# A fused attention and FFN kernel: tiles and weights are turned by TensorE through the identity in place of transposing DMA transfers

### What is the reference?

```python
xn = layernorm(x)
# s: attention without softmax, and an MLP
h1 = rmsnorm(xn) * scale1
q, k, v = split(h1 @ qkv_w.T);  q, k = exp(-0.5*q*q), exp(-0.5*k*k)
kv = einsum('bhnd,bhne->bhde', k, v)              # per head, over the whole sequence
attn = (q @ kv) / (q @ k.sum + 1e-6)
y = xn + gamma * (attn @ proj_w.T + proj_b)
s = y + gamma * (gelu(rmsnorm(y) @ conv1_w.T + conv1_b) @ conv2_w.T + conv2_b)   # hidden 2048
# FFN of the same xn; fq = blockwise FP4 quantize and dequantize (blocks of 16)
gate = fq(xn) @ fq(w_gate).T;  up = fq(xn) @ fq(w_up).T          # 1024 -> 2816
ffn = fq(silu(gate) * up) @ fq(w_down).T                          # 2816 -> 1024
out = x + s * silu(ffn)
```

### What does the change do?

All transposing DMA transfers are gone. For each turned tile TensorE does up to eight transposes of 128x128 through the identity into one PSUM bank, and ScalarE copies the bank to SBUF. This holds for xn, atz, xn2, h, and for the quantized weights and x, which are turned before they are stored to DRAM, so that they come back by plain transfers. The turns take their place in the units' order and share PSUM banks: conv1 has three banks for four, the third stage three pairs for four. Four x tiles for ten are quantized ahead of the third stage (28 for 22 in it), and the pace of the quantizer in the first stage is set a little lower.

```diff
-NXE = 10
-PA = (1260, 560, 1200)
+NXE = 4
+PA = (1160, 520, 1100)
...
-KX = 24
+KX = 20
...
+        if (what, *of) == ("k", 29, 0):
+            few, n = True, 0
+        bank = 3 + n % (2 if few else 5)
+        n += 1
...
-                y.dma_start_transpose(out=xn1T[:, t % 8, :, :], in_=xn1_of(t)[:]).then_inc(xn1T_in[t % 4], 16)
...
-                y.dma_start_transpose(out=atzT[:, t % 4, :, :], in_=atz[t % 2][:]).then_inc(atzT_in[t % 2], 16)
...
-                y.dma_start_transpose(out=xn2T[:, t % 4, :, :], in_=xn2[t % 4][:]).then_inc(xn2T_in[t % 4], 16)
...
-                y.dma_start_transpose(out=hqT[t % 2][:, c0 // P:(c0 + cw) // P, :], in_=hob[i % 3][:, 0:cw]).then_inc(hqT_in[t % 2][ci], 16)
...
-                y.dma_start_transpose(out=xqT[t % 3][:], in_=g["xq_h"][P * t:P * (t + 1), :]).then_inc(xqT_in[t % 3], 16)
+                y.dma_start(out=xqT[t % 3][:], in_=g["xq_h"][t]).then_inc(xqT_in[t % 3], 16)
...
-                y.dma_start_transpose(out=dst[:], in_=g[src][r0:r0 + nr, :]).then_inc(signal, 16)
+                y.dma_start(out=dst[:], in_=g[src][r0 // P:(r0 + nr) // P].rearrange("r p a b -> p r a b")).then_inc(signal, 16)
...
+                elif unit == "task_turn":
+                    k = of[0]
+                    w = TASKS[k][3]
+                    a.wait_ge(S["q_fl"], k + 1)
+                    a.copy(ob[k % 2][:, 0:w], turned(bank_of["task_turn", k][0], w)).then_inc(S["q_tr"], 1)
...
+            def h_copy(t, ci):
+                c0, cw, _ = CH[ci]
+                i = TURN["h", t, ci]
+                a.wait_ge(S["h_fl"], i + 1)
...
+                a.copy(hqT[t % 2][:, c0 // P:(c0 + cw) // P, :].rearrange("p a b -> p (a b)"), turned(6 + i % 2, cw)).then_inc(S["h_tr"], 1)
...
             for t in range(NT):
                 gate(t, 0)
+                if t >= 1:
+                    h_copy(t - 1, 1)
                 if t - 1 in XQ_AT:
                     magnitude(K0 + TURN["x", XQ_AT[t - 1], 0], D)
                 gate(t, 1)
+                if t >= 1:
+                    h_copy(t - 1, 2)
                 magnitude(K0 + TURN["h", t, 0], CH[0][1])
                 gate(t, 2)
+                if t - 1 in XQ_AT:
+                    xq_copy(XQ_AT[t - 1])
                 magnitude(K0 + TURN["h", t, 1], CH[1][1])
                 if t in XQ_AT:
                     x_normed(XQ_AT[t], K0 + TURN["x", XQ_AT[t], 0])
+                magnitude(K0 + TURN["h", t, 2], CH[2][1])
                 if t >= 1:
                     down_out(t - 1, 0, D, t)
-                magnitude(K0 + TURN["h", t, 2], CH[2][1])
+                h_copy(t, 0)
...
+            def turn(bi, free, src, done_signal, w=D):
+
+                name, n = free
+                pe.wait_ge(S[name], n)
+                tp = PS[:, 512 * bi:512 * (bi + 1)].bitcast(BF16)
+                for ic in range(w // P):
+                    done = pe.transpose(tp[:, P * ic:P * (ic + 1)], src[:, P * ic:P * (ic + 1)], ident[:])
+                done.then_inc(done_signal, 1)
...
-                b0 = 2 * (n % 4)
+                b0 = 2 * (n % 3)
...
-                if n >= 4:
-                    pe.wait_ge(*pair_free(n - 4))
+                if n >= 3:
+                    pe.wait_ge(*pair_free(n - 3))
...
             for t in range(NT):
                 for ci in range(3):
                     chunk("g", t, ci)
                     chunk("u", t, ci)
+                    if t >= 1 and ci < 2:
+                        h_turn("h", t - 1, ci + 1)
+                    if t - 1 in XQ_AT and ci == 2:
+                        h_turn("x", XQ_AT[t - 1], 0)
                 if t >= 1:
                     down(t - 1, ((0, 1),))
+                h_turn("h", t, 0)
+            h_turn("h", NT - 1, 1)
+            h_turn("h", NT - 1, 2)
             down(NT - 1, ((0,), (1,)))
```

More of the change, by code:

```diff
@@ L61, in before_in_slot @@
 def before_in_slot(k):
-    had = [j for j in range(max(k - 4, 0), k) if xslot(j) == xslot(k)]
+    had = [j for j in range(max(k - 6, 0), k) if xslot(j) == xslot(k)]
     return had[-1] if had else None
@@ L152, in __init__, with turn_task, store_tasks, steps @@
         self.held = []
+        self.turns = []
         self.pace = pace
+        self.ripe, self.turned = [], []
     def put(self, what, *of):
         self.units.append((what, *of))
-    def quant(self, ns):
-        self.put("quant", self.pace.take(ns))
+    def turn_task(self, k):
+        for j in [j for j, _ in self.ripe if j <= k]:
+            self.put("task_turn", j)
+            self.turned.append(j)
+        self.ripe = [r for r in self.ripe if r[0] > k]
+    def store_tasks(self):
+        for k in self.turned:
+            self.put("task_out", k)
+        self.turned = []
+    def steps(self, steps):
+        part = []
+        for what, k in steps:
+            if what == "out" and any(j <= k - 2 for j, _ in self.ripe):
+                self.put("quant", part)
+                part = []
+                self.turn_task(k - 2)
+            if what == "out" and any(j <= k - 2 for j in self.turned):
+                self.store_tasks()
+            part.append((what, k))
+            if what == "out":
+                self.ripe.append([k, 0])
+        self.put("quant", part)
+    def quant(self, ns):
+        self.store_tasks()
+        for r in self.ripe:
+            r[1] += 1
+        old = [k for k, age in self.ripe if age > 2]
+        if old:
+            self.turn_task(old[0])
+        self.steps(self.pace.take(ns))
     def group(self, what, *of):
@@ L164, in group @@
         self.held = []
+        for r in self.turns:
+            r[1] += 1
+        for t in [t for t, age in self.turns if age > 1]:
+            self.put("turn1", t)
+        self.turns = [r for r in self.turns if r[1] < 2]
         self.put(what, *of)
@@ L170, in turn, with drain @@
         self.put("norm1", t)
-        self.held.append(("turn1", t))
+        self.turns.append([t, 0])
+    def drain(self):
+        self.steps(self.pace.take(10 ** 9))
+        self.turn_task(len(TASKS))
+        self.store_tasks()
 def first_stage(pace):
@@ L255, in first_stage @@
             o.put("xx_norm", n - 4)
+        if n in (4, 6, 7):
+            o.put("atz_turn", (4, 6, 7).index(n))
         o.quant(PT[1])
@@ L260, in first_stage @@
             o.put("proj", n)
+            if n == 0:
+                o.put("atz_turn", 3)
             o.quant(PT[2])
@@ L264, in first_stage @@
             o.put("norm2", n)
-            o.put("turn2", n)
+        if n in (3, 4, 5, 7):
+            o.put("turn2", (3, 4, 5, 7).index(n))
         if n % 2 == 0 and n > 0:
@@ L272, in first_stage @@
         o.put("xx_in", t)
-    return o.units
+    return o
+TURNED = {"task_turn": "q_tr", "atz_turn": "atzT", "turn2": "xn2T"}
 def banks(units):
@@ L280, in banks @@
                      7: ("v_out", 8)}
-    n = nkv = 0
+    n = 0
+    few = False
     for what, *of in units:
-        if what not in ("flip", "k", "v", "q"):
+        if what not in ("flip", "k", "v", "q", "turn1", "task_turn", "atz_turn", "turn2"):
             continue
[L285 to L293, removed]
+        if (what, *of) == ("k", 29, 0):
+            few, n = True, 0
+        bank = 3 + n % (2 if few else 5)
+        n += 1
         use[(what, *of)] = (bank, free[bank])
-        if what == "flip":
+        if what in ("flip", "turn1"):
             free[bank] = ("xn1T_pe", of[0] + 1)
+        elif what in ("task_turn", "atz_turn", "turn2"):
+            free[bank] = (TURNED[what], of[0] + 1)
         elif what == "v":
@@ L303, in banks, with last_banks, second_stage @@
     return use, free
-def second_stage(pace):
-    o = Order(pace)
+def last_banks(units, bank_of):
+    free = "x2", 4
+    for what, *of in units:
+        if what in TURNED:
+            bank_of[(what, *of)] = (7, free)
+            free = TURNED[what], of[0] + 1
+    return free
+def second_stage(o):
+    o.units = []
     for s in range(NS):
@@ L310, in second_stage @@
         if last:
[L311 to L313 removed]
+            o.steps(o.pace.through("store", TASK["x", 1, 0]))
+            o.turn_task(TASK["x", 1, 0])
         t4 = 4 * (s + 1)
@@ L320, in second_stage @@
                 o.put("xx_norm", t4 + (oc - 2) // 2)
+            if not last and oc in (4, 6, 8, 10):
+                o.put("atz_turn", t4 + (oc - 4) // 2)
             o.quant(PC[0])
+            if last and oc == 5:
+                o.put("xqT", 0)
+                o.put("xqT", 1)
             if not last and oc in (1, 3, 5, 7):
@@ L334, in second_stage @@
                 o.put("block", *{1: ("g", 0), 3: ("u", 0), 6: ("g", 1), 9: ("g", 5), 11: ("u", 5)}[oc])
-        for j in range(0 if last else 3):
-            o.put("turn2", t4 + j)
         if last:
@@ L343, in second_stage @@
                     o.put("norm2", t4 + 3)
-                    o.put("turn2", t4 + 3)
+                if not last and (j, hh) in ((0, 0), (0, 1), (1, 0), (1, 1)):
+                    o.put("turn2", t4 + 2 * j + hh)
```

(134 more changed lines are left out.)

67 lines of the change are left out of this document (23 added, 44 removed).

### What does the profiler show before the change?

One profiled execution on the slowest core, in us unless ns is written; L12 is line 12 of the kernel. 1 busy time (PEld: TensorE's weight loads), 2 busy tenths in 40 slices (PEclk: granted clock), 3 DMA queues, 4 the chain that ended last, 5 costly groups with the idle time before them and its releaser, 6 DMA issues.

```text
span 1924.7 us, 29612 instructions; the slowest of 8 cores (1908.5 to 1924.7 us)
## 1 busy us (share of the span) xinstructions
PE 1852.5 (96%) x9142; PEld 874.8 (45%) x9142; DVE 1555.2 (81%) x1847; ACT 786.5 (41%) x991; POOL 511.5 (27%) x416
## 2 busy tenths in 40 slices
PE   6899998889999999999999999999999999999998
PEld 3444443334444444444444444444444444444443
DVE  5677886767878887978619998998998998999776
ACT  3678776755334334445312322322322323333221
POOL 3245555444134224226100111111111111111110
PEclk9999999989999999999999999999999999999999
DMA  9999987775655755656898533443443443343322
GB/s 296 220 233 244 254 245 197 205 176 159 170 150 156 158 164 145 170 150 142 170 181 176 120 96 91 120 102 88 117 106 103 98 119 90 103 118 102 92 75 68
DMA packets 367273, 287.17 MB, mean 149 GB/s; under 512 B 299024, under 2 KB 308240, under 8 KB 366096
## 3 DMA queue, kind: packets, MB, share of 16 engines
q1 hardware_dynamic: 367120, 285.29, 59.1%
HBM read 153.63 MB, written 59.24 MB: 111 GB/s over the span
## 4 chain that ended last, share of the span: by engine, by line
PE 71%; DMA 7%; SPq 6%; issue 6%; DVE 5%; POOL 3%; ACT 2%; DVEq 0%; ACTq 0%; POOLq 0%
PE PS L1511 30%; PE PS L1526 16%; PE PS L1491 9%; PE PS L1480 8%; PE PS L1464 5%; SPq L677 3%; DMA xa<-x 2%; PE PS L1354 1%; SPq L649 1%; DVE ob L980 1%; DVE q_am L950 1%; DMA phi_h<-pq 1%; PE PS L1410 1%; DMA gb<-projb 1%; DMA stg<-qkvT 1%
## 5 line engine op out<-in xcount | busy, mean ns | idle before, releaser
L1181 ACT ACTIVATE gam<-xf 128x1024 bf16<-128x1024 f32 (+1 forms) x196 | 197.9, 1009 | 439.7 <-DVE xf L966 439.7
L1511 PE MATMUL PS<-wg,xqT 128*128 128x512 bf16 (+1 forms) x1536 | 319.9, 361 | 2.0 <-DVE so L1082 2.0
L1511 PE MATMUL PS<-wu,xqT 128*128 128x512 bf16 (+1 forms) x1536 | 319.9, 361 | 0.0
L971 DVE SCALAR_TENSOR_TENSOR xf<-gam,xf 128x1024 f32<-128x1024 bf16 (+1 forms) x196 | 240.1, 1225 | 30.3 <-ACT gam L1181 29.4
L950 DVE TENSOR_REDUCE q_am<-xf 128x64 f32<-128x1024 f32 (+1 forms) x196 | 227.6, 1161 | 35.4 <-ACT xf L1185 10.2
L980 DVE SCALAR_TENSOR_TENSOR ob<-gam,q_sc 128x1024 bf16<-128x1024 bf16 (+1 forms) x196 | 239.6, 1222 | 1.1
L966 DVE SCALAR_TENSOR_TENSOR xf<-xf,q_rc 128x1024 f32<-128x1024 f32 (+1 forms) x196 | 236.9, 1208 | 1.2
L871 POOL TENSOR_TENSOR sd<-sd,sl 128x1024 f32<-128x1024 f32 x30 | 63.9, 2130 | 653.0 <-DVE ob L980 653.0
L976 DVE SCALAR_TENSOR_TENSOR gam<-gam,xf 128x1024 bf16<-128x1024 bf16 (+1 forms) x196 | 233.9, 1193 | 1.4
L1480 PE MATMUL PS<-xn2T,c1T_s 128*128 128x512 bf16 x1024 | 230.4, 379 | 1.0 <-ACT hdd L1289 0.9
L1526 PE MATMUL PS<-wdA,hqT 128*128 128x512 bf16 x1024 | 228.2, 381 | 3.3 <-DMA hqT<-ob 3.3
(11 more groups left out here) (95 smaller groups left out, 1939.2 us busy)
## 6 DMA issues: line engine op xcount, KB each, us to landing
xx<-x SPq DMA_DIRECT2D x32, 512.0 KB, 5.7
xf<-x SPq DMA_DIRECT2D x32, 512.0 KB, 4.8
xr<-x SPq DMA_DIRECT2D x32, 512.0 KB, 4.4
out<-xr SPq DMA_DIRECT2D x31, 512.0 KB, 5.4
xa<-x SPq DMA_DIRECT2D x30, 512.0 KB, 6.2
stg<-qkvT SPq DMA_DIRECT2D x24, 512.0 KB, 14.2
xf<-w_gate SPq DMA_DIRECT2D x22, 512.0 KB, 7.8
xf<-w_up SPq DMA_DIRECT2D x22, 512.0 KB, 5.9
```

Of the source, the lines that this page charges most:

```text
L971: v.scalar_tensor_tensor(y_, gam[k % 2][:, 0:w], FLOOR, y_, op.max, op.add).then_inc(S["q_sum"], 1)
L1181: a.activation(gam[k % 2][:, 0:w], xbuf(k)[:, 0:w], AF.Abs, scale=BIG).then_inc(S["q_abs"], 1)
L1511: done = pe.matmul(bank(b0 + j, GB[bi][1]), xqT[t % 3][:, ic, :], wts[bi][:, ic, :], start=(ic == 0), stop=(ic == 7))
```

### How long did it take before?

| | before |
|---|---|
| median of 3 runs | 1929.87 us |
| the profiled execution's own time | 1926.2 us |
| its span, slowest core | 1924.7 us |
| TensorE (PE) busy | 1852.5 us, 96% |
| VectorE (DVE) busy | 1555.2 us, 81% |
| ScalarE (ACT) busy | 786.5 us, 41% |
| GpSimd (POOL) busy | 511.5 us, 27% |
| DMA packets, those under 512 B | 367273, 299024 |
| DMA queue q1, share of 16 engines | 59.1% |
| mean granted clock of TensorE | 0.991 |

### What was expected?

The prediction took TensorE to bound the kernel: 1930 us, plus 128 for turns, plus 5 for new stalls, minus 25 of idle time given back, is 2038 us, with a range of 1995 to 2080 us.

### Faster or slower?

Run time went up by 8.6%.

The kernel with the change took 2094.17 and 2095.59 us, against 1926.76 to 1931.33 us before: a ratio of 1.0858 with a 95% interval of 1.0826 to 1.089, so 8.6% slower. Runs in which the cores of one die show a lower clock than the others are left out here and in all that follows. The forecast was slower, at 2038 us with a range of 1995 to 2080 us; the time lies above the range.

The account below looks back on a forecast made before the run.

Parts of the forecast that it names:

- The forecast's term for all turns: On TensorE, whole kernel: 2208 turns of 128x128 at 58 ns each inside a stream add 128 us.
- the 5 us allowed for new stalls: PSUM banks freed a little later by ScalarE from 200 to 400 us, and three pairs in the third stage: 5 us.
- the 25 us that it expected back: Less DMA traffic gives back 20 of 33.6 us of early TensorE idle time and 5 us elsewhere.
- 20 us of the idle time in the first stage: TensorE from 48 to 400 us: less DMA traffic gives back 20 of 33.6 us of idle time.
- The 5 us elsewhere: Outside the early idle time: less DMA traffic gives back 5 us.
- the small stalls: 5 us for later-freed PSUM banks and, in the third stage, three pairs leaving VectorE one chunk less of lag.
- The strongest way to end not slower: Lighter DMA removes 55 us idle, turns cost 119 us, clock gives 17 us: 1977 us, still past 2%.

### Why the direction was right and the size too small

The main cause is that the transposes were put on the one engine that had no room. In the kernel before TensorE was busy for 99% of the second and third stages (attention with the MLP, and the quantized FFN), and each 128x128 turn takes 55 ns of its stream; 2208 of them are 121 us of the 168 us by which the profiled span grew. In the third stage nothing else happened: 928 turns, 978.0 us for 928.0. With seven of every eight transposes left out and every copy, wait and bank kept, that stage went back to 937.5 us, which is 50 ns for each of the 804 turns left out. For the first two stages the turns' cost is a count times 55 ns; leaving turns out there gave back only 22.6 us for an estimated 62, as waits and a lower clock took up the room. The forecast's term for all turns, 58 ns and 128 us, was 7 us too high. The Trainium skill, "TensorE: Matmul & The Clock Gate", section "Wait — 56ns, not 53.3ns?", states a start-to-start time of 55.6 ns for matmuls of 128 columns at the full clock. The trace agrees: 0.44 us for eight, 55 ns each.

The step that failed is the 5 us allowed for new stalls. The forecast reasoned from ScalarE's share of 70% that PSUM banks would be freed "a little later"; for a wait of TensorE on the tile that it has to turn it had no term at all. These two stalls measured 62 us of span, clock loss included: with two edits that take no instruction away, a ring of four PSUM banks in the second stage and a later place for the first stage's turns, the kernel took 2031.7 us for 2094.2 and 2095.6. The forecast's sum, 2038 us, lies near that time: its turns were 7 us too high, and the 25 us that it expected back came to 26. Of the 168 us, 121 of turns and 62 of these stalls, less the 26, leave 11 us, of which 7 are more idle time in the second stage and 4 are not told apart. What was missed is that a turn by TensorE ties two engines' queues together at two points:

- Before, a late normalized tile delayed only a DMA transfer, and TensorE waited for a turned tile 4 times, 10.2 us in all. Now TensorE itself stands at the turn until ScalarE has made the tile: 27.6 us in 22 waits. With the turn two product groups later the first stage fell by 30.0 us, the total to between 2062.3 and 2065.9 us.
- All turns of the second stage shared one PSUM bank, so that each had to wait for ScalarE's copy of the one before, and ScalarE comes to the copy in its own order: 26.9 us in 16 waits of up to 4.2 us (17.8 for atz, 9.1 for xn2). After a wait of 4.21 us the granted clock stood at 0.50 for 4 us, and eight matmuls took 3.62 us for 1.89. With conv1 and the turns in one ring over the same banks the stage fell by 32.6 us, of which 22.5 us are idle time and the rest the clock (0.98 to 1.00). The Trainium skill, "Perfetto Trace Analysis", section "Optimizing Tensor Performance", asks that independent groups rotate through PSUM banks so that one group's evacuation overlaps the next group's matmuls; by that rule the single bank was the fault. The run with the ring agrees, with 610.2 us for 642.8.

Of the time that less DMA traffic was to give back, the larger part came and the smaller did not. The forecast expected 20 us of the idle time in the first stage (normalization, k, v and q) and 5 us elsewhere. As changed, the 20 us could not be seen in the total: the first stage grew by 32.1 us with 28 us of turns in it, as the new waits took the place of the old. With the turns in a later place it grew by 2.1 us in spite of 28 us of turns, so 26 us came back: idle time fell from 38.7 to 19.3 us, and the granted clock went from 0.97 to 0.98. Of the idle time 15.6 us had been waits for DMA: 10.2 us for turned tiles, which went away with the transposing transfers themselves, and 5.4 us for a plain transfer. That the lighter DMA queue (85% to 67% busy in that stage) gave the rest is argued and not isolated by a run; the quantizer's slower pace and the fewer x tiles quantized early changed with it. The 5 us elsewhere did not come: the third stage's idle time was 12.2 us before and 11.5 after. The second stage had no idle time to give back (4.3 us) and stayed 53.2 us longer with the ring, 42 of turns, 7 of more idle time and 4 not told apart.

Three bank pairs for four in the third stage were forecast as a part of the small stalls, and cost next to nothing: with one block of each turn left, three pairs and all 124 copies, the stage was 9.5 us over the one before, of which the transposes left in it are 6 to 7.

The strongest way to end not slower, 1977 us with all idle time and clock loss gone, was never near: the fastest run of a kernel with all the turns in it took 2031.0 us.

### What carries over to other kernels?

Transposing on TensorE is priced by the stretch in which it lands: where TensorE is always busy each 128x128 block of bf16 costs its time in full, 55 ns in this kernel, whatever it saves on the DMA queues. Besides the sum, list for every new instruction on the bounding engine what it waits for and when that is ready in its engine's own order; work that moves from a DMA queue to an engine with other work behind it can lose its slack, as the 22 waits for the normalized tile show. Give such turns a ring of PSUM banks together with the products around them, and place them some groups after their source.

### What was not expected of the hardware?

A wait of a few microseconds cost more than itself: after 4.2 us of waiting TensorE ran at a granted clock of 0.50 for at least 4 us, though it had been at 1.00 for the 24 us before with 96% busy. This was no single case. In the second stage of the kernel with the change TensorE waited five times for 2.5 to 4.2 us, and the granted clock is lowered at the end of each of these waits or just behind it. Three of the stretches (the clock is the third number from the end):

```profile
648.00:652.00 4.00, 3.95 (x24) 2.27 (x25) 1.19 (x2) 1.52 (x2) 2.67 (x2) 0.65 0.19 70
820.00:824.00 4.00, 3.63 (x17) 1.93 (x18) 1.24 (x2) 1.24 (x2) 2.61 (x2) 0.59 0.16 60
916.00:920.00 4.00, 4.00 (x13) 1.55 (x12) 0.90 (x2) 0.86 (x2) 2.34 (x1) 0.64 0.19 70
```

With the ring of banks these waits were gone and TensorE was busy for 10.1 us less in the stage (598.9 for 609.0) with the same instructions, at a clock of 1.00 for 0.98.

And taking work off TensorE slowed what was left: with 1922 transposes out, the clock in the first stage fell from 0.99 to 0.96 and idle time in the second rose from 33.8 to 44.9 us, so that 62 us of removed turns in these two stages gave back 22.6 us.
